# Reordering the projection's transposes and splitting a row scaling in a two-layer pair-mixing kernel

### Which function is being tuned?

```python
zn = layer_norm(layer_norm(x))                      # over 64 channels
a = m * sigmoid(zn @ w_ag + b_ag) * (zn @ w_ap + b_ap)
b = m * sigmoid(zn @ w_bg + b_bg) * (zn @ w_bp + b_bp)
p = einsum('bikc,bjkc->bijc', a, b)                 # 256x256x256 for each channel
x = x + (layer_norm(p) @ w_z + b_z) * sigmoid(zn @ w_g + b_g)
```

### Which lines change?

In both projections TensorE transposes the next unit after the first row's product instead of after the second, and turns `y` after the second row's instead of after the first; ScalarE copies the transposed unit after the second gate instead of after the third. In both combinations VectorE scales four of the eight rows of each late group, and ScalarE the other four, one activation for each row, ahead of its copy of the group before; TensorE's transposes and GpSimd's next refinement wait for both.

```diff
 # conv_project, ScalarE
                 def step(s):
                     gates(s, 0)
                     gates(s, 1)
+                    take(s + 1)
                     normalise(s + 2, 0)
                     gates(s, 2)
-                    take(s + 1)
                     gates(s, 3)
                     normalise(s + 2, 1)
 # conv_project, TensorE
                 def step(s):
                     project(s, 0)
+                    flip(s + 1)
+                    project(s, 1)
                     turn_y(s + 8)
-                    project(s, 1)
-                    flip(s + 1)
                     project(s, 2)
                     project(s, 3)
 # conv_combine
+        pn_act = m.sem("pn_act")
+        def dve_rows(n):
+            return SR if n < STEPS else SR // 2
 # TensorE, flip(n)
                     pe.wait_ge(pn_made, n + 1)
+                    if n >= STEPS:
+                        pe.wait_ge(pn_act, n - STEPS + 1)
 # VectorE, scale(n)
-                    dve.tensor_tensor(pn(n), p_rows(n, 0, SR), over(rstd[n // 4 % 2][:, n % 4, :], C), ALU.mult
-                                      ).then_inc(pn_made, 1)
+                    here = dve_rows(n)
+                    dve.tensor_tensor(pn(n)[:, 0:here, :], p_rows(n, 0, here),
+                                      over(rstd[n // 4 % 2][:, n % 4, 0:here], C), ALU.mult).then_inc(pn_made, 1)
 # GpSimd, refine(quad)
                         pool.wait_ge(pn_made, (quad - 1) * 4)
+                        if (quad - 1) * 4 > STEPS:
+                            pool.wait_ge(pn_act, (quad - 1) * 4 - STEPS)
 # ScalarE
+                def scale_rest(n):
+                    if not STEPS <= n < LAST:
+                        return
+                    act.wait_ge(refined, (n // 4 + 1) * ROOTS)
+                    if n == STEPS:
+                        act.wait_ge(chunk_used, 2 * CHUNKS)
+                    elif last_user(n) >= 0:
+                        act.wait_ge(flipped, last_user(n) + 1)
+                    for i in range(dve_rows(n), SR):
+                        ins = act.activation(pn(n)[:, i, :], p_rows(n, i, 1)[:, 0, :], ACT.Copy,
+                                             scale=rstd[n // 4 % 2][:, n % 4, i:i + 1])
+                    ins.then_inc(pn_act, 1)
...
+                    scale_rest(n + 1)
                     take_flipped(n)
```

### What did one profiled run look like?

How to read it: one execution, slowest core, us unless ns; L and a number is a source line. 1 busy time by engine, 2 the same in 40 slices (tenths; PEclk the granted TensorE clock), 3 DMA queues, 4 the chain that set the end, 5 groups by cost and what they waited for, 6 DMA issues and landing times. The chain is left out here.

```text
span 1976.8 us, 38230 instructions
## 1 busy us (share of the span) xinstructions
PE 1604.1 (81%) x10716; PEld 1065.7 (54%) x10716; DVE 1445.7 (73%) x4747; ACT 1168.0 (59%) x2726; POOL 1039.7 (53%) x1722
## 2 busy tenths in 40 slices
PE   4778857998758989788888849997747999999997
PEld 2444437786644568644444428786645444444442
DVE  5888850256879979778888840456964999999986
ACT  5898864432217979567777745332227666666651
POOL 4777740145777800066666630245865666666642
PEclk9999988999899989889999979998975999999999
DMA  3686754489886463046776655588966666666652
GB/s 112 176 214 185 208 141 137 146 267 299 266 286 190 129 261 129 21 146 198 220 222 200 192 138 159 168 288 281 285 224 158 184 180 183 185 186 186 181 139 86
DMA packets 387911, 373.40 MB, mean 189 GB/s; under 512 B 155040, under 2 KB 303264, under 8 KB 385696
## 3 DMA queue, kind: packets, MB, share of 16 engines
q1 hardware_dynamic: 342688, 304.32, 52.9%
q10 hardware_dynamic: 45056, 67.13, 10.4%
HBM read 186.80 MB, written 150.99 MB: 171 GB/s over the span
## 5 line engine op out<-in xcount | busy, mean ns | idle before, releaser
L1509 DVE TENSOR_TENSOR ex_xe<-ex_spread,ex_xd 128x512 f32<-128x512 f32 x512 | 317.6, 683 | 20.3 <-PE ex_spread L1760 17.0
L474 ACT ACTIVATE cp_sig<-cp_pv 128x384 f32<-128x384 f32 x512 | 250.5, 494 | 112.1 <-PE cp_pv L525 111.8
L1776 PE MATMUL ex_po<-ex_xe,ex_expert 128*64 128x512 f32 x1024 | 249.1, 607 | 0.0
L525 PE MATMUL cp_pv<-conv_weight,cp_zt 64*128 64x320 f32 x1024 | 189.2, 467 | 52.3 <-ACT cp_zt L465 46.2
L525 PE MATMUL cp_pv<-cp_weight,cp_zt 64*128 64x320 f32 x1024 | 174.7, 458 | 51.7 <-ACT cp_zt L465 44.5
L454 ACT ACTIVATE cp_xn<-cp_x,cp_lift,cp_rstd 128x64 f32<-128x64 f32 x512 | 196.2, 438 | 34.4 <-POOL cp_lift L402 34.4
L1631 ACT ACTIVATE ex_xn<-ex_x,ex_lift,ex_rstd 128x64 f32<-128x64 f32 x512 | 182.0, 429 | 21.0 <-POOL ex_lift L1553 21.0
L429 POOL TENSOR_TENSOR cp_b_stage<-cp_b_stage,cp_mask 128x256 f32<-128x256 f32 x256 | 151.4, 612 | 57.6 <-DVE cp_b_stage L353 57.6
L804 POOL TENSOR_TENSOR cc_p<-cc_p,cc_room 128x512 f32<-128x512 f32 x64 | 106.2, 1659 | 139.8 <-DVE cc_room L775 136.0
L351 DVE SCALAR_TENSOR_TENSOR wx<-cp_pv,cp_mask,cp_sig 128x64 f32<-128x64 f32 x512 | 131.8, 321 | 61.9 <-ACT cp_sig L474 61.7
L1599 POOL TENSOR_TENSOR ex_rest<-ex_turned,ex_rest 128x512 f32<-128x512 f32 x64 | 81.8, 1277 | 172.1 <-ACT ex_turned L1691 172.1
(11 more groups left out here) (209 smaller groups left out, 3655.4 us busy)
## 6 DMA issues: line engine op xcount, KB each, us to landing
gate_scratch<-cp_sig SPq DMA_DIRECT2D x128, 256.0 KB, 2.5
b_scratch<-cp_b_stage SPq DMA_DIRECT2D x128, 256.0 KB, 3.8
cc_room<-b_scratch SPq DMA_DIRECT2D x128, 256.0 KB, 2.7
ex_xd<-ex_xt SPq DMA_DIRECT2D x256, 128.0 KB, 2.5
cp_x<-in_x SPq DMA_DIRECT2D x64, 256.0 KB, 3.2
cc_room<-gate_scratch ACTq DMA_DIRECT2D x64, 256.0 KB, 4.3
cc_p<-in_x SPq DMA_DIRECT2D x64, 256.0 KB, 4.2
after_conv<-cc_p ACTq DMA_DIRECT2D x64, 256.0 KB, 3.8
```

Of the source, the lines that this page charges most:

```text
L474: act.activation(sig[u.mod(2)][:, :, :, i, :].rearrange("p k h c -> p h k c"), pv[slot(u, i)][:, :, 0:3 * C].rearrange("p h (k c) -> p h k ...
L525: pe.matmul(pv[slot(u, i)][:, h, 0:COLS], zt[u.mod(2)][half, i * P:(i + 1) * P], weight[half, :], start=True, stop=True).then_inc(v_made, 1)
L1509: dve.tensor_tensor(xe[u.mod(2)][:, :, h, i * P:(i + 1) * P], pb[k][:].rearrange("p (e t) -> p e t", e=EP), xd[u.mod(8)][:, h, i * P:(i + ...
L1776: ins = pe.matmul(po[h * HALF:(h + 1) * HALF, :], expert[:, e, :], xe[u.mod(2)][:, e, h, :], start=e == 0, stop=e == EP - 1)
```

### How fast was the old version?

| what | value |
|---|---|
| median of three executions | 1984.49 us |
| the profiled execution's own time | 1978.67 us |
| its span in the trace | 1976.8 us |
| TensorE busy (matmul) | 1604.1 us, 81% |
| VectorE busy | 1445.7 us, 73% |
| ScalarE busy | 1168.0 us, 59% |
| GpSimd busy | 1039.7 us, 53% |
| mean granted TensorE clock | 0.946 |

### What was predicted before the run?

The prediction took ScalarE to set the pace in layer 0's projection and VectorE to limit the late combination; 1984.5 + 57 (layer 0) + 0 (layer 1) - 8 (combination) gave about 2034 us, range 2010 to 2056.

### Faster or slower?

The kernel needs nearly the same time, 0.43% less.

The change makes the kernel slightly faster. Over 20 runs of each kernel the medians are 1972.48 us after and 1981.51 us before; the ratio is 0.9957, 95% interval 0.9945 to 0.9970, that is 8.5 us less (5.9 to 10.9). The prediction was 2034 us, 49 us more than before. The profiled execution of the kernel after has a span of 1965.7 us, 11.1 less than the profiled one before.

The account below looks back on a forecast made before the run.

Parts of the forecast that it names:

- Layer 0's projection: Layer 0's projection loop: transposes ahead of row 1 delay ScalarE's second gate; period 4.03 to about 4.94 us, about +57 us.
- The 1.47 us from the transposes to that gate: Layer 0's projection: time from the transposes' start (205.20) to the gate of the row behind them (206.67), 1.47 us.
- the handover: Layer 0's projection: from ScalarE's last normalisation to the transposes, priced 0.30 us from copy done (207.65) to product (207.95).
- ScalarE's stretch from the second gate to the last normalisation: Layer 0's projection: behind the second gate, 2.02 us of ScalarE work, then another gate and normalisation, 1.15 us.
- Layer 1's projection: Layer 1's projection loop: already 5.0 us a unit; the new loop, y's turn hidden behind ScalarE, about the same, so 0.
- The late combination: Late groups of both layers: VectorE is the limit, 2.47 us a group; splitting its scaling was counted as -8 us.
- the discount: Late combination: only 0.13 us counted over 62 groups, -8 us, though half a scaling less would give 2.0 us a group.
- floor of 2.15 us a group: Late combination: GpSimd, busy 43.46 us of the 50 us window, read as 2.15 us for a group.
- The way to the other side: Strongest counter-case: transposes don't delay the second gate, layer 1 loses 0.9 us a unit, combination gains 12 us: about 1890 us; faster 0.10.

### Why was the prediction wrong?

The prediction was 2034 us, slower by 49; measured was 0.43% faster, 1972.48 us beside 1981.51. The main cause of the outcome: the split of the late scaling saves 23 us by itself (with it alone the ratio to the kernel before was 0.9883), and the new projection orders lose 19 us by themselves (1.0097), a loss of 32.6 us in layer 0 and a gain of 13.5 in layer 1. The mechanism that the prediction named for layer 0's projection is there, and so is its limit of the late combination; three terms of the sum were mis-sized, all to the same side. Only the three together bring the sum under zero, and one of the errors, a handover, is in two of them.

**Layer 0's projection: right mechanism, +57 forecast, +32.6 measured.** The forecast was that the transposes of the next unit, put in front of row 1, wait for ScalarE's last normalisation and so hold up ScalarE's gate of row 1, the second of its four. They do: that gate waits 1.14 us in each unit, and with the transposes moved behind row 1, and nothing else changed, that wait falls to 0.29 us and the kernel's ratio from 0.9957 to 0.9644. The 1.47 us from the transposes to that gate were right too. The failed step is the handover, the time from the end of ScalarE's normalisation to the start of the transposes that wait for it. The prediction took 0.30 us, from another handover of the kernel before: from ScalarE's copy to row 0's product. It was 0.05. Behind row 0's wait stand semaphore increments and another wait in TensorE's queue; behind the transposes' wait stand waits, but no increment. With one increment put behind the transposes' wait the handover became 0.27 us and layer 0's stage 305.3 us, +47.1 to before; with the wait for the copy put last in the kernel before, with nothing behind it, that handover fell to 0.06 us. The rest of the error, 0.12 us a unit, is in ScalarE's stretch from the second gate to the last normalisation, added up to 3.17 us: the first pair of normalisations was counted to its end, 0.78 us, where the next gate starts 0.67 us behind its start, and the stretch took 3.05. The trace of before had the right price in another stage. In the late combination VectorE's scaling ends at 1424.19, and the transposes, which wait for it without an increment, start at 1424.25:

```profile
1423.20 0.99 DVE L769 TENSOR_TENSOR wx<-wx,cc_rstd 128x512 f32<-128x512 f32 x1
...
1424.25 0.66 PE L706 MATMUL cc_tp<-ident,wx 128*128 128x128 f32 x4 [0.90 <-DVE wx L769]
```

**Layer 1's projection: 0 forecast, -13.5 measured.** The step was that the new loop, 4.94 us, is about the 5.0 that a unit took already. It is the same error again, since the same handover is in this loop: it took 4.73. ScalarE's stretch, 3.20 us here, was near the 3.17 forecast. The run with the one increment behind the transposes' wait shows it: there layer 1's stage took 312.4 us against 313.6 before, near the forecast zero.

**The late combination: -8 forecast, -24.5 measured.** That VectorE is the limit was right, and so was its price, 2.0 us a group with half a scaling less; 2.06 was measured, against 2.46 before. With ScalarE's half of the scaling left out altogether a group still took 2.09 us, and with a fifth row on VectorE 2.20. Two steps failed. The larger is the discount: the prediction's own floor of 2.15 us a group would have been 0.32 us under its 2.47, some 20 us over 62 groups, but it counted 0.13, 8 us, for which it gave no row. Nothing of the kind that it named beside the floor, ScalarE's four activations, held a group up. The smaller is the floor itself, from GpSimd's busy share, 43.46 of 50 us, read as 2.15 us of work for a group. Part of that was waiting. Two stretches of the timeline show it, before:

```profile
1430.41 1.01 DVE L769 TENSOR_TENSOR wx<-wx,cc_rstd 128x512 f32<-128x512 f32 x1
1430.57 1.95 POOL L804 TENSOR_TENSOR cc_p<-cc_p,wx 128x512 f32<-128x512 f32 x1 [0.36 <-DVE wx L775]
```

and after:

```profile
561.15 0.57 DVE L777 TENSOR_TENSOR a_res<-a_res,cc_rstd 128x256 f32<-128x256 f32 x1
561.30 1.51 POOL L814 TENSOR_TENSOR cc_p<-cc_p,a_res 128x512 f32<-128x512 f32 x1 [0.72 <-DVE a_res L783]
...
564.14 1.28 POOL L814 TENSOR_TENSOR cc_p<-cc_p,a_res 128x512 f32<-128x512 f32 x1
...
564.50 0.67 DVE L783 TENSOR_TENSOR a_res<-cc_po,a_res 128x512 f32<-128x512 f32 x1
```

GpSimd's same addition takes 1.28 us beside VectorE's gating, which reads one operand from PSUM, 1.51 when it meets a scaling of 0.57 us and 1.95 when it meets one of 1.01. A shorter scaling therefore shortens GpSimd's busy time as well (mean of the addition 1805 to 1441 ns), and the floor moved away with the work: 2.06 us was reached, under the 2.15. With half of the addition left out the mean of VectorE's scaling fell from 650 to 585 ns and the group to 2.0 us, which is the other direction of the same holding up. The Trainium skill's page "SBUF — State Buffer", section "SBUF: two separate sides", says that a VectorE operation with two SBUF inputs and a GpSimd operation that reads SBUF take one shared pair of ports in turn, for a whole instruction. The rows agree but for 0.2 us: by that rule, as an estimate from these rows, an addition that starts 0.16 us into the scaling of 1.01 us would take 0.85 + 1.28 = 2.13 us and the row has 1.95; one that starts 0.15 us into the scaling of 0.57 us would take 1.70 and has 1.51.

**The way to the other side** that the prediction named, that the transposes would not hold up the second gate, did not come about: the kernel came out faster by the sizes of the terms. Where that hold was taken away, with the transposes moved behind row 1, the kernel took 1908.68 us; the prediction had given about 1890 for that way.

### What carries over to other kernels?

Price a handover from a row with the same kind of wait, and look at what stands behind the wait in the queue: in the kernel before, 0.25 us in loops of 4 and 5 us were worth 29 us of the whole. An engine's busy share is a floor only if its instructions are not held up by the engine that the change relieves; compare the same instruction's shortest and mean duration first (GpSimd's addition before: 1.25 and 1.81 us). Where a limit gives a price, count that price, or name the row that says why it should be less. When the order of work in a loop is changed, follow each engine's first instruction back to its last input: the transposes wanted an input that came last in the step, and one place later in the order was worth 62 us.

### What did the runs show of the hardware that was not expected?

A semaphore increment between a wait and the work in TensorE's queue is not free: one raised the handover from 0.05 to 0.27 us, with two further waits behind the first in both kernels. Taking two increments and a wait away from behind another wait lowered that handover from 0.30 to 0.06 us, and in the kernel before this alone was worth a ratio of 0.9852; the shares of the three are not separated.

VectorE's scaling and GpSimd's addition lengthen each other: the addition from 1.28 us to 1.51 or 1.95, and in the kernel after every fourth scaling from 0.57 to some 0.71 us and one near the end of layer 0's stage to 1.58; with half of the addition left out none took over 0.65.
